# Causal attention beside a mixture of experts: the order of the score pieces, and what stands beside which

## The edit

Within each half of a group, the three query-major pieces come in opposite order: first the one of two parts (256 and 128 keys), then 384 keys, then 512. The value products stand beside the second, fourth and sixth pair instead of the first, third and fifth, the projections of queries and keys beside the first and third instead of the second and fourth, and the value projection, the turn of the attention and the output projection each one pair earlier. The turn of the outputs and their normalisation (`N_AT`) move from the sixth pair to the fifth; ScalarE's copy of the summed outputs (`evac_o`) moves behind the last exponentials. VectorE joins the maxima after the fifth pair, and TensorE waits for the join and for the last reduction by its slot. Two banks of the expert stage change places.

```diff
-N_AT = 5
+N_AT = 4
 def pair_at(at):
-    return divmod(PAIRS - 1 - at, 3)
+    return 1 - at // 3, at % 3
 # slots_of
-            if p == 1 and i == 2 and n + 1 < NB:
+            if p == 0 and i == 2 and n + 1 < NB:
                 out.append("V")
-            if p == 3 and i == 3 and n > 0:
+            if p == 2 and i == 3 and n > 0:
                 out.append("OP")
 # ring_of
-            if pair in (1, 3) and i < 2 and n + 2 < NB:
+            if pair in (0, 2) and i < 2 and n + 2 < NB:
                 out.append(("QK"[i], pair // 2))
-            if pair == 3 and i == 2 and n > 0:
+            if pair == 2 and i == 2 and n > 0:
                 out.append("AT")
+def last_maxima(g):
+
+    if g < AHEAD:
+        return slot(("S", g, PAIRS - 1), None, "pro")
+    return slot(("S", (g - AHEAD) % NI, PAIRS - 1), Batch((g - AHEAD) // NI))
-        h_ps, y_ps, xT_ps = [st[:, k] for k in range(2)], [st[:, 2], wk[:, 1 - first, 0]], [po, wk[:, 1 - first, 1]]
+        h_ps, y_ps, xT_ps = [st[:, k] for k in range(2)], [wk[:, 1 - first, 0], st[:, 2]], [po, wk[:, 1 - first, 1]]
 # ScalarE, step
                     exps(b, i, 0)
-                    exps(b, i, 1)
                     if i < 2 and most:
                         evac_qk(b.plus(2), i, halves=(0,))
+                    exps(b, i, 1)
                     exps(b, i, 2)
-                    exps(b, i, 3)
                     if i < 2 and most:
                         evac_qk(b.plus(2), i, halves=(1,))
                     if i == 2 and b.n > 0:
                         evac_at(b.plus(-1), b, None)
+                    exps(b, i, 3)
                     exps(b, i, 4)
+                    exps(b, i, 5)
                     if i > 0 or b.n > 0:
                         evac_o(b if i else b.plus(-1), (i - 1) % NI)
-                    exps(b, i, 5)
 # VectorE, maxima
-                if at == PAIRS - 1:
-
+                if at == 4:
+
+                    w, n = slot(("S", i, 3), key_b, where)
                     dve.wait_ge(wk_free[w], n)
                     nc.vector.tensor_tensor(nm[i % 2][:, 2, :], nm[i % 2][:, 2, :], nm[i % 2][:, 0, :],
-                                            ALU.min).then_inc(nm_done, 1)
+                                            ALU.min).then_inc(tiles_joined, 1)
 # VectorE, step
-                        if pair == 1 and i == 2 and b.n + 1 < NB:
+                        if pair == 0 and i == 2 and b.n + 1 < NB:
                             put_v(b.plus(1), "V", b, None)
-                        if pair == 3 and i == 3 and b.n > 0:
+                        if pair == 2 and i == 3 and b.n > 0:
                             add_out(b.plus(-1), b)
 # TensorE, scores
                 if turns is not None:
-                    pe.wait_ge(nm_done, turns + 1)
+                    last_w, last_n = last_maxima(turns)
+                    pe.wait_ge(tiles_joined, turns + 1)
+                    pe.wait_ge(wk_free[last_w], last_n)
 # TensorE, step
-                        if pair == 1 and i == 2 and b.n + 1 < NB:
+                        if pair == 0 and i == 2 and b.n + 1 < NB:
                             project_v(b.plus(1), "V", b)
-                        if pair % 2 == 0 and weighs:
+                        if pair % 2 == 1 and weighs:
                             weigh(prev, (i - 1) % NI, ((0,), (1,), (2, 3))[pair // 2])
-                        if pair in (1, 3) and i < 2 and b2.n < NB:
+                        if pair in (0, 2) and i < 2 and b2.n < NB:
                             project(b2, i, halves=(pair // 2,))
-                        if pair == 3 and i == 3 and b.n > 0:
+                        if pair == 2 and i == 3 and b.n > 0:
                             project_out(b.plus(-1), b)
-                        if pair == 3 and i == 2 and b.n > 0:
+                        if pair == 2 and i == 2 and b.n > 0:
                             turn_attn(b.plus(-1), b)
```

More of the change, by code:

```diff
@@ L321, in block_kernel @@
         stacked = [sem(f"stacked{i}") for i in range(NI)]
-        nm_done = sem("nm_done")
+        tiles_joined = sem("tiles_joined")
         mrow_done = sem("mrow_done")
@@ L927, in add_out @@
                 dve.wait_ge(out_bias_added, NB)
-                wait(dve, results_added, added_by(NI * (b.n + 1) + 3, 3) if key_b else 2 * NT)
+                wait(dve, results_added, added_by(NI * (b.n + 1) + 3, 2) if key_b else 2 * NT)
                 row = b.at(TJ * b.n, TJ)
@@ L1149, in step @@
                             read_expert(pair - 3)
-                        if period + 1 == NI * EXPERTS_AT and pair == N_AT:
+                        if period + 1 == NI * EXPERTS_AT and pair == PAIRS - 1:
                             first_w1()
```

## The program it belongs to

```python
# x: (8, 512, 128)
xn = _layernorm(x)
qkv = (xn @ qkv_w.T + qkv_b).reshape(B, S, 3, H, Hd).transpose(2, 0, 3, 1, 4)
q, k, v = rope(qkv[0]), rope(qkv[1]), qkv[2]
scores = jnp.einsum('bhqd,bhkd->bhqk', q, k) / math.sqrt(Hd)
scores = jnp.where(causal, jnp.finfo(scores.dtype).min, scores)
attn = jax.nn.softmax(scores, axis=-1)
out = jnp.einsum('bhqk,bhkd->bhqd', attn, v)
out = out.transpose(0, 2, 1, 3).reshape(B, S, D) @ out_w.T + out_b
x = x + out + moe(xn)   # top 2 of 8 experts, gelu, 128 -> 512 -> 128
```

## Where the time went without the edit

| | |
|---|---|
| median of 3 runs | 587.35 us (580.74 to 590.98) |
| profiled execution, its own time | 582.67 us |
| its span in the profile | 580.9 us |
| TensorE busy | 504.4 us, 87% |
| VectorE busy | 408.5 us, 70% |
| ScalarE busy | 327.7 us, 56% |
| chain that ended last | TensorE 63%, VectorE 20%, issue 6%, ScalarE 4% |
| reduction of maxima (L884 and L882) | 200.2 us busy |
| exponentials (L733) | 181.0 us busy |

### Its profile

How to read it: one execution, slowest core, us unless ns; L and a number is a source line. 1 busy time by engine, 2 the same in 40 slices (tenths; PEclk the granted TensorE clock), 3 DMA queues, 4 the chain that set the end, 5 groups by cost and what they waited for, 6 DMA issues and landing times.

```text
span 580.9 us, 13582 instructions
## 1 busy us (share of the span) xinstructions
PE 504.4 (87%) x4563; PEld 321.9 (55%) x4563; DVE 408.5 (70%) x814; ACT 327.7 (56%) x826; POOL 223.3 (38%) x237
## 2 busy tenths in 40 slices
PE   6967878798888899879999999999888988889886
PEld 4623334334434443469999999996444444444434
DVE  6966557788777867755656566665797898878833
ACT  1301554465665566556666666666755655665673
POOL 4499520058878878100000000000771583333350
PEclk8965798899999999979999999999999999999998
DMA  8260263221352254432222222220312423311121
GB/s 230 52 185 3 76 177 102 65 67 38 115 169 88 65 155 124 169 79 64 70 65 67 66 65 68 63 63 26 86 45 80 105 57 92 108 51 44 32 62 38
DMA packets 57987, 49.01 MB, mean 84 GB/s; under 512 B 8144, under 2 KB 47312, under 8 KB 57808
## 3 DMA queue, kind: packets, MB, share of 16 engines
q1 hardware_dynamic: 42768, 33.20, 20.7%
q0 software_dynamic: 4096, 8.40, 4.9%
q10 hardware_dynamic: 11072, 6.75, 4.2%
HBM read 17.44 MB, written 16.19 MB: 58 GB/s over the span
## 4 chain that ended last, share of the span: by engine, by line
PE 63%; DVE 20%; issue 6%; ACT 4%; SPq 2%; DMA 2%; ACTq 1%; DVEq 1%
PE st L1433 11%; PE po L1272 11%; PE st L1217 11%; DVE nm L884 9%; PE st L1238 7%; PE wk L1442 5%; PE st L1442 5%; PE wk L1255 4%; ACT probs L733 4%; PE st L1292 3%; DVE nm L882 3%; SPq L412 2%; PE wk L1242 1%; ACTq L412 1%; PE wk L1229 1%
## 5 line engine op out<-in xcount | busy, mean ns | idle before, releaser
L733 ACT ACTIVATE probs<-st 128x384 f32<-128x384 f32 (+1 forms) x384 | 181.0, 523 | 154.2 <-PE st L1238 143.5
L884 DVE TENSOR_REDUCE nm<-wk 128x2 f32<-128x1024 f32 (+2 forms) x161 | 170.6, 1062 | 51.1 <-PE wk L1255 45.5
L1217 PE MATMUL st<-stack 32*128 32x512 f32 (+3 forms) x512 | 93.0, 397 | 49.9 <-DVE nm L884 30.2
L1217 PEld LDWEIGHTS st<-stack 32*128 32x128 f32 x512 | 45.1, 185 | 137.0 <-ACT probs L733 86.6
L780 ACT ACTIVATE scratch<-st,scratch 128x128 f32<-128x128 f32 x284 | 81.2, 369 | 49.8 <-PE st L1433 49.8
L1229 PE MATMUL wk<-stack 32*128 32x512 f32 (+3 forms) x512 | 92.6, 399 | 8.5 <-ACTq L672 4.1
L566 POOL TENSOR_TENSOR scratch<-scratch,rope_sb 128x512 f32<-128x512 f32 x14 | 17.9, 1277 | 198.8 <-ACT scratch L665 192.0
L1272 PE MATMUL po<-probs,v_sb 128*9 128x512 f32 (+3 forms) x1024 | 87.6, 438 | 0.0
L631 POOL DMA_INDIRECT late<-y_dram,place x64 | 60.7, 949 | 67.6 <-DVE acc L1138 56.6
L1433 PE MATMUL st<-scratch 128*128 128x128 f32 x568 | 79.9, 285 | 4.2 <-ACT scratch L773 3.0
L1433 PEld LDWEIGHTS st<-scratch 128*128 128x128 f32 x568 | 70.5, 195 | 8.1 <-issue 3.5
(11 more groups left out here) (129 smaller groups left out, 623.7 us busy)
## 6 DMA issues: line engine op xcount, KB each, us to landing
stack<-halves SPq DMA_DIRECT2D x92, 128.0 KB
xg_dram<-late ACTq DMA_DIRECT2D x12, 384.0 KB, 4.8
late<-xg_dram SPq DMA_DIRECT2D x71, 64.0 KB, 1.8
y_dram<-scratch SPq DMA_DIRECT2D x71, 64.0 KB, 1.6
xn_room<-in_w_dram SPq DMA_DIRECT2D x1, 2064.0 KB, 8.8
acc<-in_x_dram SPq DMA_DIRECT2D x8, 256.0 KB, 5.6
w_sb<-in_w_dram SPq DMA_DIRECT2D x8, 256.0 KB
stack<-zeros SPq DMA_DIRECT2D x28, 64.0 KB
```

The lines of the kernel that those rows point to most:

```text
L733: nc.scalar.activation(probs[i % 2][:, 2 * gp + h, at:at + w], st[:, n % ST_BANKS, 0:w], ACT.Exp, scale=SCALE).then_inc(st_free, 1)
L884: nc.vector.tensor_reduce(dst, src, AX.X, ALU.max, negate=True).then_inc(wk_free[w], 1)
L1217: last = nc.tensor.matmul(st[:, (n + h) % ST_BANKS, col:col + width], k[r, i_k, kt * P:kt * P + P], q[r, i_k, kt * P:S], start=piece == 0, ...
```

## A guess before measuring

No engine alone bounds a period; TensorE carries most of the chain, closed by a VectorE wait. Terms of +2, -2 and +0.5 us summed to about +0.5 us on 587.35, forecast as no change: 587 us, range 577 to 597.

## Timing with the edit

Slower: a run takes 1.1% more time than it did.

The changed kernel takes 593.03 us (median of 20 runs, 585.59 to 601.16), the kernel before 585.33 us (20 runs, 580.74 to 594.42) on the same chips. The ratio is 1.0112, with an interval of 1.0075 to 1.0148: slower by about 6.5 us, clear of the noise and within 2%. Runs disturbed by a lower clock are left out of ratios; the medians and ranges given here hold all runs. The profiled execution took 589.60 us, its span is 587.8 us.

A forecast was written before the change was run, and what follows sets the result against it.

The forecast's parts named there:

- One period stands for all: Attention periods: waits read in one period kind were multiplied by twelve, seven and 28; no separate term for the first eight.
- A period with projections costs 0.2 us more, some 2 us in all: Twelve periods with projections: +0.1 us at the sixth pair's wait, +0.1 us after the first pair's exponentials, some +2 us.
- The wait of 0.71 us: TensorE's wait on VectorE's last reduction, closing each period; predicted to move one pair forward, to the sixth pair.
- The fourth period of a batch gives 0.3 us, since most of the 1.32 us returns: TensorE's 1.32 us wait at the output projection goes, mostly returning before the sixth pair; 0.3 us for each of seven, -2 us.
- The third period: no term: Third period of a batch: the prediction's sum held no term of its own for it.
- The epilogue adds 0.5 us: Epilogue: about 0.5 us more, since the outputs are copied after the last exponentials.
- The strongest way to slower: First pair's exponentials and reduction before the sixth each add 0.4 us in 28 periods, 610 us; slower by over 2%: 0.18.

## Review

### Why the prediction was wrong

The prediction was 587 us, no change, from a sum of +0.5 us. The kernel became 1.0112 times as slow, about 6.5 us more.

**The main cause.** VectorE's instructions between SBUF tiles (the cast of queries into `halves`, the subtraction behind it, the join of maxima) are held while GpSimd's rotary products run. Such meetings are not more frequent in the changed kernel: in the first trace of each, seven of these instructions took at least 0.45 us too long in the kernel before and five in the changed one. But before none took over 1.8 us, and the change put one of 3.23 us where TensorE waits for it. In the seventh period the cast took 3.23 us instead of 0.42 us, TensorE stood 3.94 us behind it, and its granted clock was 0.54 in the eleven microseconds that followed (1.00 in that stretch before). The seventh and eighth period took 29.5 us instead of 23.7. This was tested by taking it away: with GpSimd's products cut to 8 columns in both kernels, the ratio of the changed kernel to the kernel before fell from 1.0112 to about 1.0049, so 3.7 of the 6.5 us are put down to these meetings. The cut gave the changed kernel 0.97% and the kernel before 0.34%. The three ratios have intervals of 0.003 to 0.004 to each side, and the 1.0112 comes from other runs than the two with the cut, so the 3.7 us is good to about 3 us and no better; by medians, the difference fell from 7.7 to 2.4 us. Nor do all the meetings lie in the first eight periods: with the old order there and the new one behind, the kernel still took 1.0107 times as long as the kernel before (8 runs), and with the products cut 0.9988 times.

**The rest.** Some 2.9 us remain with the products cut. The changed order is slower in the first six periods even without the meeting in the seventh. Counted from the start of the span, the seventh period began 138.7 to 141.9 us on in five traces with the new order in the first eight periods and 135.4 to 137.7 us on in five with the old one, 4.3 us sooner on the average. VectorE does the routing in these periods and runs late. In the second period TensorE waited 1.96 us on it where it had waited 0.82 us; in the fourth and sixth it waited 1.45 and 1.21 us ahead of the turn of outputs, which now needs a slot one pair sooner, where the waits on reductions had been 1.11 and 0.92 us. No run isolates these waits, and the cut left the rotary products of the first two batch rows whole: with it, a cast of the changed kernel at 61 us still took 2.08 us. A third part is the clock: in a second trace of the changed kernel it was at its lower level for 17 us at the very end, with no meeting ahead, and the end took 33.5 us instead of 27.4. What brought it down there stays open.

Point by point:

- *One period stands for all.* This is the step that failed. I read the waits of one batch after the experts, and multiplied by twelve, seven and 28. The first eight periods, a quarter of the attention, have other work on VectorE and a GpSimd queue that runs by itself through eight scatters and the products behind them. There the seventh period began 1.5 us later than before, its cast came 1.8 us later and the products only 0.8 us later: before, it began 1.4 us ahead of them, after, 0.4 us. The sum has no term for either engine's lateness there, and none for two engines holding one another.
- *A period with projections costs 0.2 us more, some 2 us in all.* In three of four quiet periods it cost nothing, so the term of 2 us was not there. From the start of one first pair to the next, the four after the experts took 11.03, 10.99, 10.98 and 11.29 us instead of 11.01 to 11.02. The wait of 0.71 us moved to the sixth pair and stayed 0.70 us, as read.
- *The fourth period of a batch gives 0.3 us, since most of the 1.32 us returns.* The return is as told: 0.30 us stayed there, 0.62 and 0.50 us came back later in the period. The size was about right: 11.75 and 11.76 us instead of 11.94 in the two batches after the experts, 11.15 instead of 11.68 in the twelfth period, but 11.07 instead of 10.88 in the 28th. VectorE is a little less full than I summed, 10.0 of 11.9 us busy, since its rows overlap at their starts.
- *The third period: no term.* A missing term, and the larger part of what the change gains. The value projection stood behind the transpose of maxima and held the slot of the third pair: waits of 0.45 and 0.42 us. One pair earlier, it waited 0.17 us. The third period took 11.66 and 11.61 us in the two batches after the experts instead of 12.19 and 12.15. The four periods of a batch there took 45.4 and 45.6 us instead of 46.2 and 46.1. In the seven periods from the ninth to the fifteenth, 2.4 us came off.
- *The epilogue adds 0.5 us.* It added 1.4 us from the last transpose on in the first trace, and the six periods ahead of it 1.1 us, which I had left out. Without projections the wait ahead of the sixth pair is not covered: 10.0 us a period instead of 9.8, and 10.0 instead of 9.0 in the last with query-major scores.
- *The strongest way to slower, 0.4 us twice in each of 28 periods, 610 us.* Not what happened. I named an even cost and not a rare large one.

### What to carry to other kernels

A tuned kernel with a free-running engine in it has a phase as well as a length. Before reordering one engine's work, list the VectorE instructions that work from SBUF to SBUF and GpSimd's elementwise ones, see how far apart they lie in each stage, and count a margin of a microsecond or less as a risk of several. Read the predicted rows from each stage with its own mix of work. If the times of a kernel fall in groups, shorten the suspected instruction in both kernels: here that took the two within 2.4 us of one another, where moving it in time only moved the meeting.

### What the runs showed of the hardware

A VectorE instruction between SBUF tiles can be held by GpSimd for more than one instruction. The cast that began 0.42 us ahead of the first product ended 0.3 us after the second one's end (148.92 against 148.63 us). Joins of the maxima, 0.15 us of work, took 3.09 and 3.18 us beside two products. Another join of the kernel before, begun during the first product, ended 0.02 us behind the second (184.55 against 184.53 us):

```profile
182.76 1.79 DVE L888 TENSOR_TENSOR nm<-nm 128x4 f32<-128x4 f32 x1
```

```profile
183.23 1.30 POOL L567 TENSOR_TENSOR scratch<-scratch,rope_sb 128x512 f32<-128x512 f32 x1
```

A reduction out of PSUM was not stretched: one of the kernel before took 1.23 us from 185.28 us on, beside the sum of the products, which ran from 184.60 to 185.87 us. Beside GpSimd's indirect DMAs the cast took its 0.42 us: one of the kernel before at 154.76 us ran within the one that lasted from 154.40 to 155.36 us.

The Trainium skill, SBUF — State Buffer, section "SBUF: two separate sides", says that VectorE and GpSimd share one pair of SBUF ports as an exclusive lock, which VectorE needs in its two-port modes or with two inputs in SBUF, and that whichever starts first keeps it for its whole instruction while the other blocks. The traces agree in that the join above, 0.16 us of work, ended only with GpSimd's product. They differ in two points. The hold was longer than one instruction: cast and join were held through two. And by its start in the profile the cast was first, 0.42 us ahead, and was the one that waited.

The price of a wait on TensorE was more than the wait. After 3.94 us of standing, value products took 1.90 us instead of 1.05 us, and the period after the one with the wait was 1.65 us longer too. The lower clock also came without a long wait ahead of it: in the second trace of the changed kernel it was 0.51 from 563 to 580 us, where the waits ahead were those of the first trace, in which it stayed at 1.00. Over the 20 executions of the changed kernel the time follows the mean granted clock: 585.6 us at 0.959, 589.8 at 0.948, 594.0 at 0.939 and 601.2 at 0.923.
